# Earlier and spread tile loads, seven kept tiles, four y buffers and a hint on the tile loops' closing branch

## What was changed

SP loads rows of tiles 0 to 3 once the scatters of the first 13 groups are done, if the count of expert 0 at that point (`placed_early`) is at least 1,024, else once all are. The kept ("late") tiles are seven instead of four; they lie in one store with the staging of weights and adjacency, and are loaded one each after tiles 6, 8, ... 18. SP reads the places of four tiles (rows and weights) in one go (`places`). y has four buffers instead of two, with four semaphores. The tile loops of PE, DVE, ACT and POOL have `hint_back_edge=True`. (Renamed accesses to the late store, `rows_of(t)` and `w2_of(t)`, are left out.)

```diff
-LATE_TILES = 4
+LATE_TILES = 7
+LATE_WORDS = 2 * (D + 2) + F + D
 LATE_FROM = TILES - LATE_TILES
+RAMP = 20
+EARLY_GROUPS = 13
+LATE_AT = tuple(range(6, RAMP, 2))
...
-        w_in = sb("w_in", [128, 2, 2, F])
-        b_in = sb("b_in", [128, 2, F])
-        w_shift = sb("w_shift", [128, F])
+        late_store = sb("late_store", [128, LATE_TILES * LATE_WORDS])
+        w_in = late_store[:, 0:4 * F].rearrange("p (s a n) -> p s a n", s=2, a=2)
...
-        rows = sb("rows", [128, 4 + LATE_TILES, 2, ROW])
-        w2_t = sb("w2_t", [128, 4 + LATE_TILES, 2 * F + 2 * D], F16)
+        rows = sb("rows", [128, 4, 2, ROW])
+        w2_t = sb("w2_t", [128, 4, 2 * F + 2 * D], F16)
...
-        y = sb("y", [128, 2, 2, D])
+        y = sb("y", [128, 4, 2, D])
...
+            def places(first, count):
+                known = "the table's entries are made from counts of rows and clipped experts"
+                _, at = nc.values_load_multi_w_load_instructions(
+                    tile_at[0:1, first:first + count, :] if isinstance(first, int) else tile_at[0:1, bass.ds(first, count), :],
+                    engines=[sp.engine], min_val=0, max_val=SPARE + (SPARE_TILES - 1) * TILE,
+                    skip_runtime_bounds_check_because=known, bass_reorder=False)
+                return [(at[2 * n], nc.s_assert_within(at[2 * n + 1], 0, EXPERTS * WSPAN // 2,
+                                                       skip_runtime_bounds_check_because=known)) for n in range(count)]
...
             sp.wait_ge(s_b2_sum, 2)
+            at = places(0, 4)
+            for n in range(2):
+                load_w2(Tile(0, n), at[n][1])
+            sp.wait_ge(s_padded, 16 * EXPERTS)
+            sp.wait_ge(s_spare, 16)
+            sp.wait_ge(s_rows_ready, 1)
+            for n in range(3):
+                need = sp.value_load(rows_ready[0:1, n:n + 1], min_val=16 * J * RANKS * ((EARLY_GROUPS + 2 - n) // 3),
+                                     max_val=16 * J * RANKS * ((GROUPS + 2 - n) // 3))
+                wait_apart(sp, (s_scattered[n], need))
             for n in range(4):
-                load_w2(Tile(0, n), slice(n, n + 1))
+                load_rows(Tile(0, n), at[n][0])
+            for n in range(2, 4):
+                load_w2(Tile(0, n), at[n][1])
+            late_at = places(LATE_FROM, LATE_TILES)
             for n in range(3):
                 sp.wait_ge(s_scattered[n], 16 * J * RANKS * ((GROUPS + 2 - n) // 3))
-            sp.wait_ge(s_padded, 16 * EXPERTS)
-            sp.wait_ge(s_spare, 16)
-            for n in range(4):
-                load_rows(Tile(0, n), slice(n, n + 1))
             sp.wait_ge(s_w2hi, EXPERTS)
             sp.wait_ge(s_w2lo, EXPERTS)
-            for n in range(LATE_FROM, TILES):
-                load_rows(Tile(0, n), slice(n, n + 1))
-                load_w2(Tile(0, n), slice(n, n + 1))
-            for n in range(4, 8):
-                load_rows(Tile(0, n), slice(n, n + 1))
-                load_w2(Tile(0, n), slice(n, n + 1))
-            with sp.Fori(2, LATE_FROM // 4) as k:
+            sp.wait_ge(s_w1hi, EXPERTS + 1)
+            sp.wait_ge(s_w1lo, EXPERTS + 1)
+            sp.wait_ge(s_adj_turned, GROUPS)
+            for n in range(4, RAMP):
+                if n % 4 == 0:
+                    at = places(n, 4)
+                load_rows(Tile(0, n), at[n % 4][0])
+                load_w2(Tile(0, n), at[n % 4][1])
+                if n in LATE_AT:
+                    m = LATE_AT.index(n)
+                    load_rows(Tile(0, LATE_FROM + m), late_at[m][0])
+                    load_w2(Tile(0, LATE_FROM + m), late_at[m][1])
+            with sp.Fori(RAMP // 4, LATE_FROM // 4) as k:
+                at = places(k * 4, 4)
                 for v in range(4):
-                    t = Tile(k, v)
-                    load_rows(t, bass.ds(t.number, 1))
-                    load_w2(t, bass.ds(t.number, 1))
-            for n in range(LATE_FROM // 4 * 4, LATE_FROM):
-                load_rows(Tile(0, n), slice(n, n + 1))
-                load_w2(Tile(0, n), slice(n, n + 1))
+                    load_rows(Tile(k, v), at[v][0])
+                    load_w2(Tile(k, v), at[v][1])
...
-            with eng.Fori(1, TILES // 8) as k:
+            with nc.Fori(1, TILES // 8, engines=[eng.engine], hint_back_edge=True) as k:
...
-                    wait(s_y_out[t0.slot], (t0.half - 1) * 32)
+                    wait(s_y_out[t0.slot4], t0.quarter * 32)
...
+                link(dve.tensor_scalar(placed_late[:, :], placed_early[:, :], 4.0 * TILE, 16.0 * J * RANKS, ALU.is_lt, ALU.mult))
+                for n in range(3):
+                    last = dve.tensor_scalar(rows_ready[:, n:n + 1], placed_late[:, :],
+                                             16.0 * J * RANKS * ((EARLY_GROUPS + 2 - n) // 3), None, ALU.add)
+                last.then_inc(s_rows_ready, 1)
...
+                if g.number == EARLY_GROUPS:
+                    dve.tensor_copy(placed_early[:, :], before[0:1, 0, 0:1])
...
-                    wait(s_y_out[t1.slot], t1.half * 32)
+                    wait(s_y_out[t1.slot4], t1.quarter * 32)
```

More of the change, by code:

```diff
@@ L95, in __init__ @@
         self.home, self.loads = (4 + self.number - LATE_FROM, 1) if self.late else (self.slot4, self.quarter + 1)
+        self.kept = self.number - LATE_FROM if self.late else None
 def waiter(eng):
@@ L130, in build @@
         swapped = sb("swapped", [128, J])
-        part_done = sb("part_done", [1, 2, RANKS, 2], I32)
+        rows_ready = sb("rows_ready", [1, 3], I32)
+        placed_early, placed_late = sb("placed_early", [1, 1]), sb("placed_late", [1, 1])
+        part_done = sb("part_done", [1, 2, RANKS, 4], I32)
         bias_f = sb("bias_f", [64, D])
@@ L138, in build @@
         b2_shared = sb("b2_shared", [128, D])
-        w_in = sb("w_in", [128, 2, 2, F])
-        b_in = sb("b_in", [128, 2, F])
-        w_shift = sb("w_shift", [128, F])
+        late_store = sb("late_store", [128, LATE_TILES * LATE_WORDS])
+        w_in = late_store[:, 0:4 * F].rearrange("p (s a n) -> p s a n", s=2, a=2)
+        b_in = late_store[:, 4 * F:6 * F].rearrange("p (s n) -> p s n", s=2)
+        w_shift = late_store[:, 6 * F:7 * F]
         wr_in = sb("wr_in", [128, EXPERTS])
-        adj_t = sb("adj_t", [128, 2, J, NODES])
+        adj_t = late_store[:, 7 * F:7 * F + 2 * GT].rearrange("p (s j n) -> p s j n", s=2, j=J)
         stats1, stats2 = sb("stats1", [128, J, 6]), sb("stats2", [128, J, 6])
@@ L178, in build, with rows_of, w2_of @@
         tile_e, row_steps, tile_last = sb("tile_e", [1, TILES]), sb("row_steps", [1, TILES]), sb("tile_last", [1, TILES])
-        tile_row = sb("tile_row", [1, TILES], I32)
-        tile_w, tile_word = sb("tile_w", [1, TILES], I32), sb("tile_word", [1, TILES], I32)
-        rows = sb("rows", [128, 4 + LATE_TILES, 2, ROW])
-        w2_t = sb("w2_t", [128, 4 + LATE_TILES, 2 * F + 2 * D], F16)
+        tile_at = sb("tile_at", [1, TILES, 2], I32)
+        tile_w = sb("tile_w", [1, TILES], I32)
+        rows = sb("rows", [128, 4, 2, ROW])
+        w2_t = sb("w2_t", [128, 4, 2 * F + 2 * D], F16)
         y_b = sb("y_b", [128, 2, 2, D])
         meta = sb("meta", [128, 4, 2, 2])
-        y = sb("y", [128, 2, 2, D])
+        y = sb("y", [128, 4, 2, D])
         veps32, rstd32 = veps[:, :, :].bitcast(I32), rstd[:, :, :].bitcast(I32)
         row32 = row[:, :, :, :, :].bitcast(I32)
-        rows16 = rows[:, :, :, :].bitcast(F16)
-        rows32 = rows[:, :, :, :].bitcast(I32)
+        late_tiles = late_store[:, :].rearrange("p (t w) -> p t w", t=LATE_TILES)
+        def rows_of(t):
+            if t.late:
+                return late_tiles[:, t.kept, 0:2 * ROW].rearrange("p (a r) -> p a r", a=2)
+            return rows[:, t.slot4, :, :]
+        def w2_of(t):
+            if t.late:
+                return late_tiles[:, t.kept, 2 * ROW:LATE_WORDS]
+            return w2_t32[:, t.slot4, :]
         meta32 = meta[:, :, :, :].bitcast(I32)
@@ L211, in build @@
         second_part = w16[:, 0:2 * GRAPHS * D].bitcast(F32).rearrange("p (b d) -> p b d", d=D)
-        w_words, w2_words = w16[:, :].bitcast(I32), w2_t[:, :, :].bitcast(I32)
+        w_words = w16[:, :].bitcast(F32)
         def bank_y(slot):
@@ L225, in build @@
         s_w2_in = [sem(f"w2_copied{n}") for n in range(4 + LATE_TILES)]
-        s_y_out = [sem(f"y_scattered{n}") for n in range(2)]
+        s_y_out = [sem(f"y_scattered{n}") for n in range(4)]
         s_second_in = [sem(f"second_part_loaded{n}") for n in range(BLOCKS)]
@@ L247, in build @@
         s_down, s_y = sem("down_done"), sem("y_ready")
-        s_counts, s_table, s_chain = sem("counts_done"), sem("table_ready"), sem("table_steps")
+        s_rows_ready, s_counts, s_table, s_chain = sem("rows_ready_known"), sem("counts_done"), sem("table_ready"), sem("table_steps")
         s_pad_at = sem("padding_rows_ready")
@@ L350, in _, with load_rows @@
             sp.wait_ge(s_table, 1)
-            def load_rows(t, col):
```

(58 more changed lines are left out.)

## The computation

```python
x = x + adj @ (layernorm(x) @ weight) + bias
n = layernorm(x)                                   # 8192 tokens, D = 128, F = 512, E = 8
shared = gelu(n @ W1s + b1s) @ W2s + b2s
topw, topi = top_k(softmax(n @ Wr), 2); topw /= sum(topw)
routed = sum over the 2 picks e of topw[e] * (gelu(n @ W1p[e] + b1p[e]) @ W2p[e] + b2p[e])
x = x + shared + routed
```

## Baseline

| | before |
|---|---|
| median of 3 runs | 463.63 us |
| the profiled execution's own time | 460.83 us |
| its span | 459.1 us |
| its mean granted TensorE clock | 0.949 |
| PE / DVE / POOL / ACT busy | 393.6 / 357.8 / 307.1 / 281.4 us |

### Its profile

The page is one execution under the profiler, slowest core; times in us unless marked ns, Lnnn a source line. Parts: engine busy times, 40 slices in busy tenths (PEclk is TensorE's granted clock), DMA queues, the critical chain, the costliest instruction groups (busy, mean ns, idle before and its releaser), DMA issues.

```text
span 459.1 us, 15122 instructions
## 1 busy us (share of the span) xinstructions
PE 393.6 (86%) x4303; PEld 336.7 (73%) x4304; DVE 357.8 (78%) x1436; ACT 281.4 (61%) x513; POOL 307.1 (67%) x375
## 2 busy tenths in 40 slices
PE   3859999999999998866999999999999999998100
PEld 3546777878777876655888898999898989898100
DVE  4589999989889797615677888888888888776594
ACT  3356666657677566307577777877777877777000
POOL 6247577777776777733367788878888886887500
PEclk9967999999999999989899999999999999999855
DMA  7739324462524611456555555565555556566799
GB/s 210 233 92 290 103 84 133 98 191 84 153 80 117 201 56 55 147 182 193 185 193 175 204 192 198 187 206 199 198 203 196 195 195 201 195 219 191 228 365 301
DMA packets 65198, 81.79 MB, mean 178 GB/s; under 512 B 8482, under 2 KB 43812, under 8 KB 65156
## 3 DMA queue, kind: packets, MB, share of 16 engines
q1 hardware_dynamic: 48068, 59.24, 41.3%
q0 software_dynamic: 8640, 17.84, 11.6%
q10 hardware_dynamic: 8448, 4.20, 3.1%
HBM read 33.97 MB, written 24.02 MB: 126 GB/s over the span
## 4 chain that ended last, share of the span: by engine, by line
issue 27%; POOL 17%; PE 9%; DMA 7%; DVE 5%; SPq 1%; POOLq 1%; ACT 0%; DVEq 0%
POOL routed_parts L526 11%; DMA arena<-routed_parts 5%; POOL routed_rows L507 4%; POOL meta L534 2%; DVE x L1396 2%; PE banks L885 2%; PE banks L900 2%; PE banks L730 2%; PE banks L717 1%; DMA rows<-routed_rows 1%; DMA w<-routed_parts 1%; DMA routed_rows<-row,slots 1%; PE banks L871 1%; SPq L401 0%; PE banks L766 0%
## 5 line engine op out<-in xcount | busy, mean ns | idle before, releaser
L526 POOL DMA_INDIRECT routed_parts<-y,meta x142 | 154.7, 1089 | 59.2 <-issue 29.6
L507 POOL DMA_INDIRECT routed_rows<-row,slots x128 | 126.3, 987 | 54.9 <-issue 35.1
L885 PE MATMUL banks<-xT,w 128*128 128x256 f16 x852 | 118.2, 276 | 4.3 <-DVE xT L1356 2.1
L657 ACT ACTIVATE h<-banks 128x512 f32<-128x512 f32 x142 | 83.5, 588 | 58.4 <-PE banks L885 49.0
L1360 DVE SCALAR_TENSOR_TENSOR h<-h 128x512 f16<-128x512 f32 x142 | 97.8, 689 | 22.5 <-ACT h L660 18.4
L900 PE MATMUL banks<-w_t,h 128*128 128x128 f16 x1704 | 107.6, 220 | 2.2 <-DVE h L1360 2.1
L900 PEld LDWEIGHTS banks<-w_t,h 128*128 128x128 f16 x1704 | 101.5, 98 | 4.5 <-issue 1.9
L660 ACT ACTIVATE h<-h 128x512 f16<-128x512 f32 x142 | 89.5, 630 | 5.0
L885 PEld LDWEIGHTS banks<-xT,w 128*128 x852 | 74.8, 98 | 18.4 <-issue 7.4
L730 PEld LDWEIGHTS banks<-w_s,arena 128*128 128x128 f32 x512 | 65.1, 191 | 13.6 <-DVE x L1242 4.1
L730 PE MATMUL banks<-w_s,arena 128*128 128x128 f32 x512 | 66.1, 276 | 2.9 <-DVE x L1242 2.9
(11 more groups left out here) (118 smaller groups left out, 442.9 us busy)
## 6 DMA issues: line engine op xcount, KB each, us to landing
w_t<-w SPq DMA_DIRECT2D x71, 320.0 KB, 2.7
rows<-routed_rows SPq DMA_DIRECT2D x71, 130.0 KB, 2.2
adj_t<-in_adj SPq DMA_DIRECT2D x16, 256.0 KB
arena<-routed_parts SPq DMA_DIRECT2D x16, 256.0 KB
w<-routed_parts SPq DMA_DIRECT2D x16, 256.0 KB, 5.7
out<-x ACTq DMA_DIRECT2D x16, 256.0 KB, 4.4
routed_parts<-y,meta POOLq DMA_INDIRECT x142
b_in<-in_L_ffn_b1p SPq DMA_DIRECT2D x8, 256.0 KB
```

Of the source, the lines that this page charges most:

```text
L507: pool.indirect_dma_start(routed, bass.IndirectOffsetOnAxis(ap=slots[:, g.slot3, r, j:j + 1], axis=0), row[:, g.slot3, j, r, :], None).the ...
L526: pool.indirect_dma_start(parts, bass.IndirectOffsetOnAxis(ap=meta32[:, t2.slot4, a, 1:2], axis=0), y[:, t2.slot, a, :], None).then_inc(s_ ...
L657: act.activation(h[:, u, :], banks[:, 4 + u, :], ACT.Gelu, scale=1.0 / (XS * WS)).then_inc(t_gelu, 1)
L885: mm = pe.matmul(banks[:, 4 + u, v * TILE:(v + 1) * TILE], w16_at(at, 0, a, 2 * u + v), xT[:, t0.slot, b, 0:TILE], start=m == 0, stop=m == 2)
```

## Measured

The edit hardly moved the run time (+0.43%).

The changed kernel took 463.29 us (median of 20 runs), the kernel before 463.14 us in the same 20 rounds. The ratio leaves out disturbed runs, of which the kernel before had several (up to 473.7 us), so it is not that of the two medians: 1.0043, with an interval of 1.0025 to 1.0061. The changed kernel is 0.4% slower, against a forecast of 453.5 us. The profiled execution took 463.5 us, its span is 461.7 us.

The account below looks back on a forecast made before the run. It took TensorE and GpSimd as almost level in the routed stage, and both entry waits as on the path. Gains of 2.2 + 3.8 + 1.5 + 2.0 = 9.5 us off 463.6 gave 453.5 us, between 447.5 and 460.

Parts of the forecast that it names:

- The loop: Routed stage: TensorE and GpSimd almost level, eight tiles in 23.81 us against GpSimd's 23.44; 0.37 us left per loop turn.
- The first entry wait: Before the first tile: TensorE's 3.02 us wait for rows shrinks, only a 0.69 us add must stay; 2.2 us gain.
- The second entry wait: At tile 4: the 3.79 us wait goes once late tiles are spread over steps 6 to 18; 3.8 us gain.
- The hint: Turns of the tile loops: hiding them saves at most 7 x 0.37, or 2.6 us; 1.5 us counted.
- The tail: Kernel's end: first-part loads reached three tiles earlier, four y buffers keep GpSimd's scatter off DVE's way; 2 us gain.
- The strongest way to a slower kernel: SP's eight reads and late tiles delay rows, stalling TensorE 0.25 us a tile over 71 tiles: 475 us; slower 0.05.
- The sum: Whole kernel: 2.2 + 3.8 + 1.5 + 2.0 = 9.5 us off 463.6, so about 453.5 us.

## Looking back

### Why the prediction was wrong

The main cause of the outcome is a read that grew: in each tile TensorE's queue reads the place of the tile's weights from SBUF into a register, and that read went from 0.336 to 0.534 us on average while the tile's period went from 3.01 to 3.21 us; over the 53 to 57 tiles between 225 and 395 us this is some 11 us, which ate the gain. It grew because SP, reading eight places at once, became prompt: its 320 KB of weights were in flight at the moment of the read. Reading eight at once in the old kernel, and nothing else, gave the same 0.534 us and the same 3.21 us and made it slower (465.7 against 460.8 us). With the weights loads cut to 8 KB the changed kernel took 452.3 us at 0.323 us a read and 3.01 us a tile; without the per-tile read, 449.8 us.

Point by point:

- The loop: "TensorE and GpSimd run almost level", GpSimd needs 2.93 us a tile when nothing holds it, and so only the hint would change the loop, by 1.5 us of gain. This step failed. From the sixth tile to the 65th the changed kernel took 11.7 us more. The 2.93 us were the pace of TensorE's queue, read included, and GpSimd only followed it: with the read left out, GpSimd's copies came 2.88 us apart where TensorE did. So the sum had no term for the instructions between TensorE's matmuls, nor for what SP's new pace would do to them, although TensorE's waits put down to "issue", with no engine behind them, were there to be read.
- The first entry wait, 2.2 us of gain forecast. The wait fell from 3.02 to 0.94 us as forecast, but 0.5 us came of it at the first tile: the graph stage ended 1.6 us later, with the clock at its lower level (granted 0.50, that is 1.2 GHz) between 192 and 195 us and 0.91 on average from 186 to 204 us, where it was 1.00 before. TensorE had stood 2.02 us instead of 1.61 us for DVE ahead of that. In the runs of the changed kernel and its variants the first tile started at 203.4 to 203.9 us where the clock was 0.91, and at 201.7 and 202.4 us where it was 1.00. Why it falls in one and not in the other was not tried; a wait of 2.0 to 2.3 us stood ahead of both. In the first tiles 1.0 us was won back, since the kernel before had its lower clock there, behind its wait of 3.02 us.
- The second entry wait, 3.8 us of gain. It went, and with the low clock behind it that gave 4.9 us. But the four kept tiles loaded ahead of tile 4 were not its only cause: with them still there and only the reads of eight at once, it went away too, and with the new order of loads and single reads no wait stood at tile 4 either. Either part alone removed it. The entry as a whole gave 6.4 us, forecast 6.0; that the two agree is in part luck, as the shares were others.
- The hint, 1.5 us of gain, at most 0.37 us for each of seven turns. None showed. The mean period with and without it was 3.21 us. The loop goes back only six times, and TensorE's branch back took 0.21 us without the hint and 0.23 us with it: there was no long fetch to hide at the turn. Behind the loop TensorE stood 2.19 us in mid-tile, which it did not without the hint; with the slow clock that followed, two tiles took 9.9 us instead of 5.9. "Runtime: NRT & Kernel Launch" of the Trainium skill, section Instruction fetch mechanics, says that prefetch of instructions is sequential and that a taken branch outside the current window makes the engine wait for its fetch. At the turn no such wait shows in 0.21 us. The stops of 1.64 to 2.19 us behind hinted loops are absent in the three kernels without the hint and in one with it, the one whose loop lacked the per-tile read. In the four kernels with the stop, a 16 KB packet of an instruction queue started 2.3 to 2.4 us after the loop's last branch, and TensorE went on 1.4 to 1.5 us after that packet's end (in the changed kernel the packet ran from 406.41 to 408.17 us, TensorE went on at 409.63); in the hinted kernel without a stop it started 1.2 us after the branch. That agrees with a late fetch of the code behind the loop; for which engine the packet was, the records do not say, so this is not shown.
- The tail, 2 us of gain. The end came 34.6 us behind the last turning of rows instead of 40.2 us, and GpSimd's last scatter ended 11.7 us behind it instead of 15.0. Not all of this is gain: without the hint the last turning came 4.1 us earlier and the end only 2.5 us earlier, so part of a delay of TensorE is taken up here. SP did not reach the first-part loads three tiles earlier: it issued them 1.26 us earlier, and they took 26.03 us instead of 24.00. Which part of the change shortened the tail was not tried.
- The strongest way to a slower kernel was seen in the wrong direction: reading eight values was to make SP late. It made SP early, and early was what cost. The run with single reads had the late rows (7.0 us of waits between 204 and 275 us) that I had feared of the other form.
- The sum: 9.5 us off 463.6 are 454.1 us and not 453.5, which does not matter beside the error of the loop.

The account from the first to the last turning of rows: 215.0 us before, 223.6 us after, 8.6 us more. The first five tiles take 5.9 us away (4.9 for the second entry wait with its slow clock, 1.0 behind the first wait), the loop up to the 65th tile adds 11.7 (of which the read is some 11), the stop behind the loop 4.0, and the last tiles take away 1.1, with a period of 2.87 us where before there were steps of up to 3.85 us. With 0.5 us at the entry and 5.6 us behind the last turning, that leaves the span 2.6 us longer (461.7 against 459.1).

### What to carry to other kernels

When an engine is 95% busy with short instructions, its queue is a resource of its own: list what stands in it between the busy instructions, register reads above all, and time them in the trace. A load issuer that is made faster does not only deliver earlier, it moves its traffic against everything that reads the same memory; after such a change compare the durations of the small reads, and if they grew, shift the order of loads before undoing the change (here rows ahead of weights alone took the changed kernel from 0.4% slower than the kernel before to 0.7% faster). Before hinting a branch, read in the trace how long it takes, and look behind a hinted loop as well as at its turn.

### What the runs showed of the hardware

- A register read of one word from SBUF by TensorE's queue took 0.30 us where SP's queue kept the DMA engines 56% busy and 0.45 to 0.84 us where it kept them 91% busy, and it lay in series with the matmuls at a period of 2.9 to 3.2 us a tile. "DMA: Bandwidth & Descriptors" of the Trainium skill, section Latency and other measured facts, gives a floor of about 600 ns for a `tensor_load`; the traces here have 0.297 us at least, so the measurement decides.
- SP's read of eight words took 2.28 us (median of 12), that of one word 0.27 us: nothing is saved in the reading itself. What is saved is what goes with each single read, a register operation of 0.15 us and a bounds check of 0.02 us among others. "Runtime: NRT & Kernel Launch" of the Trainium skill, section Instruction fetch mechanics, has about 200 ns a register for loads even in bulk; here it was 2.28 / 8, or 0.285 us a word, and the measurement decides.
- The loads disturbed the read by their bytes: 8 KB instead of 320 KB at the same moments brought it from a median of 578 to 303 ns.
- A branch back to the start of a loop of eight tiles took TensorE's queue 0.21 us (median), with a prefetch hint 0.23 us; the branch that fell through took 0.08 to 0.09 us.
